# A two-layer feature-crossing tower: gathers over 15 slabs, fields turned a quarter later, one chunk used two quarters ahead, folds moved

### What does this kernel compute?

```python
# B = 2048 rows, M = 39 fields, D = 16, S1 = S2 = 128
def _cin_layer(x0, xk, W, b):
    out = jnp.einsum('bhd,bmd,shm->bsd', xk, x0, W) + b[None, :, None]
    return jax.nn.relu(out)

e = jnp.stack([tbl_0[ids[:, 0]], ..., tbl_38[ids[:, 38]]], axis=1)   # (2048, 39, 16)
x1 = _cin_layer(e, e, W1, b1)
x2 = _cin_layer(e, x1, W2, b2)
z = jnp.concatenate([x1.sum(axis=-1), x2.sum(axis=-1)], axis=-1)
h = jnp.concatenate([z, dense_ctx], axis=1)
h = jnp.maximum(h @ W_top1 + b_top1, 0.0)
h = jnp.maximum(h @ W_top2 + b_top2, 0.0)
y = h @ W_top3
```

### What was edited?

The next tile's 39 gathers stand in 15 of a tile's slabs (24 in slabs 7 to 15, 15 in slabs 0 to 5 of the next tile) in place of 13. The fields are copied, turned and kept a quarter later in the tile (slabs 6 and 7), and the rest's pairs are made in the third quarter, their load standing behind the first quarter's spread. Chunk 0 is made in a quarter's third slab and used in its fourth, for the quarter after next. Folds 1, 2, 0 and the last steps stand later, and the four steps that add 512 elements a partition become three, of 1024, 512 and 512.

```diff
-FOLDS = QDIMS + 5
+FOLDS = QDIMS + 4
-FIELDS_AT = (0, 2, 4)
-TURN_AT = (0, 3, 2)
-KEEP_AT = (0, 3, 4)
-FIRST_FIELDS_AT = (1, 3, 4)
-FIRST_TURN_AT = (2, 0, 2)
-FIRST_KEEP_AT = (2, 0, 4)
-LATER_AT = (1, 4)
-SOONER_AT = (1, 4)
+FIELDS_AT = (1, 2, 4)
+TURN_AT = (1, 3, 2)
+KEEP_AT = (1, 3, 4)
+LATER_AT = (3, 4)
+SOONER_AT = (3, 4)
-PAIRS_AT = {(3, 9): (2, 0), (0, 1): (1, 1), (0, 3): (1, 2), (0, 6): (1, 3), (1, 1): (1, 4), (1, 3): (1, 5)}
-USE_AT = {(0, 6): (1, 0), (1, 1): (1, 1), (1, 4): (1, 2), (1, 6): (1, 3), (1, 8): (1, CHUNKS),
+PAIRS_AT = {(2, 1): (2, 0), (0, 1): (1, 1), (0, 3): (1, 2), (0, 6): (1, 3), (1, 1): (1, 4), (1, 3): (1, 5)}
+USE_AT = {(3, 7): (2, 0), (0, 6): (1, 1), (1, 4): (1, 2), (1, 6): (1, 3), (1, 8): (1, CHUNKS),
           (2, 2): (1, 4), (2, 5): (1, 5)}
-REST_AT = (1, 2, 1)
-REST_HIGH_AT = (1, 2, 5)
-REST_LOW_AT = (2, 1, 9)
+REST_AT = (2, 2, 9)
+REST_HIGH_AT = (2, 3, 4)
+REST_LOW_AT = (2, 3, 9)
-FOLD_AT = {(0, 3): [1], (1, 3): [2], (2, 3): [3], (2, 6): [4, 5], (2, 9): [6], (3, 1): [7],
-           (3, 3): [8], (3, 6): [0]}
+FOLD_AT = {(0, 6): [1], (1, 6): [2], (2, 3): [3], (2, 6): [4], (3, 1): [5], (3, 3): [6], (3, 6): [7, 0]}
-P2_AT = (1, 1, 9)
+P2_AT = (0, 3, 9)
-GATHER_SLAB = 3
-FIRST_TABLES = 13
-LAST_SLAB = 6
-FIRST_GATHER_SLAB = 7
+GATHER_SLAB = 7
+EARLY_SLABS = 6
+LATE_TABLES = 24
+FIRST_TABLES = 20
...
                     write_fields(t + 1)
+                    spread_fields(t + 1, 0)
                     load_rest(t + 1)
-                    for q in range(QUARTERS - 1):
-                        spread_fields(t + 1, q)
-                        copy_rest(t + 1, q)
+                    spread_fields(t + 1, 1)
+                    copy_rest(t + 1, 0)
+                    copy_rest(t + 1, 1)
+                    spread_fields(t + 1, 2)
+                    copy_rest(t + 1, 2)
...
-                        if first and i < LAST_SLAB:
+                        if i < EARLY_SLABS and not last:
+                            begun = FIRST_TABLES if first else LATE_TABLES
+                            for f in range(begun + (FIELDS - begun) * i // EARLY_SLABS,
+                                           begun + (FIELDS - begun) * (i + 1) // EARLY_SLABS):
                                 gather(f, idx)
...
-                    into, lane = [(0, 2), (1, 3), (0, 1), (0, 4)][step - QDIMS]
-                    nc.vector.tensor_tensor(out=folded[:, :, S2 * into:S2 * (into + 1)],
-                                            in0=folded[:, :, S2 * into:S2 * (into + 1)],
-                                            in1=folded[:, :, S2 * lane:S2 * (lane + 1)],
+                    n, lane = [(2, 2), (1, 1), (1, 4)][step - QDIMS]
+                    nc.vector.tensor_tensor(out=folded[:, :, 0:S2 * n], in0=folded[:, :, 0:S2 * n],
+                                            in1=folded[:, :, S2 * lane:S2 * (lane + n)],
                                             op=ALU.add).then_inc(fold_step, 1)
```

More of the change, by code:

```diff
@@ L86 @@
 LOW_AT = {(0, 9): (1, 2), (1, 1): (1, 3), (1, 6): (1, 4), (1, 9): (1, 5)}
-REST_AT = (1, 2, 1)
-REST_HIGH_AT = (1, 2, 5)
-REST_LOW_AT = (2, 1, 9)
-FIRST_REST_AT = (2, 2, 6)
-FIRST_REST_HIGH_AT = (2, 3, 0)
-FIRST_REST_LOW_AT = (2, 3, 3)
+REST_AT = (2, 2, 9)
+REST_HIGH_AT = (2, 3, 4)
+REST_LOW_AT = (2, 3, 9)
+FIRST_REST_AT = (2, 3, 6)
+FIRST_REST_HIGH_AT = (3, 0, 0)
+FIRST_REST_LOW_AT = (3, 0, 3)
 HEAD_ORDER = [2, 3, 4, 5, 0, 1]
-FIRST_PAIRS_AT = {(0, 3): (1, 2), (0, 6): (1, 3), (0, 9): (1, 4), (1, 1): (1, 5), (1, 3): (1, 0), (1, 6): (1, 1)}
+FIRST_PAIRS_AT = {(0, 3): (1, 2), (0, 6): (1, 3), (0, 9): (1, 4), (1, 1): (1, 5), (1, 3): (1, 0), (1, 6): (1, 1),
+                  (3, 3): (2, 0)}
 FIRST_USE_AT = {(1, 2): (1, 2), (1, 4): (1, 3), (1, 6): (1, 4), (1, 8): (1, 5), (2, 0): (1, 0), (2, 2): (1, 1),
@@ L115 @@
               (3, 1, 6): ("dense", 2), (3, 2, 1): ("dense", 3)}
-GATHER_SLAB = 3
-FIRST_TABLES = 13
-LAST_SLAB = 6
-FIRST_GATHER_SLAB = 7
+GATHER_SLAB = 7
+EARLY_SLABS = 6
+LATE_TABLES = 24
+FIRST_TABLES = 20
 BLOCK_FIELDS = P // DIM
-LAST_TABLES = FIELDS - FIRST_TABLES
 def chunk_at(places, first_places, here, first_quarter):
@@ L528, in _ @@
             write_fields(1)
+            spread_fields(1, 0)
             load_rest(1)
-            spread_fields(1, 0)
             spread_fields(1, 1)
@@ L614, in tile @@
                         i = QDIMS * q + d
-                        from_slab = FIRST_GATHER_SLAB if first else GATHER_SLAB
-                        if i == from_slab and not last:
+                        if i == GATHER_SLAB and not last:
                             pool.wait_ge(gathered, (t + 1) * (16 * FIELDS))
@@ L628, in tile @@
                             add_more(t - 1, QUARTERS - 1, QDIMS - 1)
-                        if first and i < LAST_SLAB:
-                            for f in range(FIRST_TABLES + LAST_TABLES * i // LAST_SLAB,
-                                           FIRST_TABLES + LAST_TABLES * (i + 1) // LAST_SLAB):
+                        if i < EARLY_SLABS and not last:
+                            begun = FIRST_TABLES if first else LATE_TABLES
+                            for f in range(begun + (FIELDS - begun) * i // EARLY_SLABS,
+                                           begun + (FIELDS - begun) * (i + 1) // EARLY_SLABS):
                                 gather(f, idx)
-                        if i >= from_slab and not last:
-                            j, late_slabs = i - from_slab, SLABS - from_slab
-                            for f in range(FIELDS * j // late_slabs, FIELDS * (j + 1) // late_slabs):
+                        if i >= GATHER_SLAB and not last:
+                            j, slabs = i - GATHER_SLAB, SLABS - GATHER_SLAB
+                            for f in range(LATE_TABLES * j // slabs, LATE_TABLES * (j + 1) // slabs):
                                 gather(f, idx)
@@ L643, in _ @@
             add_more(TILES - 1, QUARTERS - 1, QDIMS - 1)
-            pool.wait_ge(gathered, TILES * 16 * FIELDS)
+            pool.wait_ge(gathered, (TILES - 1) * (16 * FIELDS) + LATE_TABLES * 16)
         @block.scalar
@@ L797, in tile @@
                                 copy_act_fields(1)
-                            if (q, d, g) == (FIRST_FIELDS_AT if first else FIELDS_AT) and not last:
+                            if (q, d, g) == FIELDS_AT and not last:
                                 copy_fields(t + 1)
@@ L805, in tile @@
                                 copy_act_fields(0)
-                            if (q, d, g) == (FIRST_KEEP_AT if first else KEEP_AT) and not last:
+                            if (q, d, g) == KEEP_AT and not last:
                                 keep_fields_t(t + 1, second=first)
@@ L1223, in tile @@
                                               nth=1 if first and q + lead == 1 else None)
-                            if (q, d, g) == (FIRST_TURN_AT if first else TURN_AT) and not last:
+                            if (q, d, g) == TURN_AT and not last:
                                 turn_fields(t + 1)
```

### Where does the old version spend its time?

The page is one execution under the profiler, slowest core; times in us unless marked ns, Lnnn a source line. Parts: engine busy times, 40 slices in busy tenths (PEclk is TensorE's granted clock), DMA queues, the critical chain, the costliest instruction groups (busy, mean ns, idle before and its releaser), DMA issues.

```text
span 2286.7 us, 45285 instructions
## 1 busy us (share of the span) xinstructions
PE 2143.4 (94%) x9089; PEld 1681.7 (74%) x9089; DVE 1933.3 (85%) x5325; ACT 1903.9 (83%) x6628; POOL 1275.8 (56%) x1198
## 2 busy tenths in 40 slices
PE   0799999999999999999999999999999999998998
PEld 0577777777777777777777777777777777776775
DVE  1689799888888988988998898989889888987983
ACT  1688788888898888888888888988888888887894
POOL 7576465656746465664646556465656646564220
PEclk9999999999999999999999999999999999999999
DMA  3788888898988888898888989988888998888670
GB/s 98 162 154 186 185 172 184 171 186 174 188 189 168 184 168 186 176 188 190 169 183 171 187 169 188 193 168 186 176 184 167 185 193 175 181 176 175 129 145 1
DMA packets 173740, 389.43 MB, mean 170 GB/s; under 512 B 32305, under 2 KB 57953, under 8 KB 173361
## 3 DMA queue, kind: packets, MB, share of 16 engines
q0 software_dynamic: 94944, 273.94, 65.9%
q1 hardware_dynamic: 78160, 112.92, 17.0%
q10 hardware_dynamic: 434, 0.79, 0.1%
HBM read 99.03 MB, written 7.35 MB: 47 GB/s over the span
## 4 chain that ended last, share of the span: by engine, by line
PE 56%; DMA 17%; DVE 9%; issue 6%; SPq 6%; ACT 3%; POOL 2%; DVEq 1%; ACTq 0%; POOLq 0%
PE parts L1214 16%; PE parts L1216 14%; PE parts L1215 14%; DMA rest_other<-spread_from 6%; DMA lanes<-lanes 5%; DVE lanes L1069 5%; PE x_sum L1178 3%; DMA other<-spread_from 2%; PE x_sum L1173 2%; PE x_sum L1175 2%; PE x_sum L1174 2%; SPq L377 2%; DMA spread_from<-fields_t 2%; POOL rows L572 2%; DVE folded L949 2%
## 5 line engine op out<-in xcount | busy, mean ns | idle before, releaser
L1214 PE MATMUL parts<-w_high,x_high 128*128 128x512 f32 (+1 forms) x2560 | 1060.0, 414 | 67.7 <-DVE lanes L1069 60.8
L1069 DVE SCALAR_TENSOR_TENSOR lanes<-parts,act_fields,lanes 128x128 f32<-128x128 f32 x3328 | 952.7, 346 | 144.4 <-PE parts L1216 141.8
L779 ACT ACTIVATE scaled<-parts,act_fields 128x128 f32<-128x128 f32 x3072 | 875.4, 391 | 155.4 <-PE parts L1216 142.9
L1215 PE MATMUL parts<-w_low,x_high 128*128 128x512 f32 (+1 forms) x2560 | 989.6, 387 | 3.1 <-issue 3.1
L1216 PE MATMUL parts<-w_high,x_low 128*128 128x512 f32 (+1 forms) x2560 | 990.8, 387 | 0.0
L779 ACT ACTIVATE lanes<-parts,act_fields 128x128 f32<-128x128 f32 x3072 | 872.1, 406 | 122.2 <-PE parts L1216 114.9
L572 POOL DMA_INDIRECT rows<-tbl,idx x663 | 791.5, 1194 | 203.1 <-issue 199.5
L1214 PEld LDWEIGHTS parts<-w_high,x_high 128*128 128x128 f32 x2560 | 482.1, 188 | 249.2 <-DVE lanes L1069 125.7
L601 POOL DMA_DIRECT2D lanes<-scaled x256 | 244.0, 953 | 648.2 <-ACT scaled L779 582.1
L1215 PEld LDWEIGHTS parts<-w_low,x_high 128*128 128x128 f32 x2560 | 482.6, 189 | 113.3 <-issue 30.3
L1216 PEld LDWEIGHTS parts<-w_high,x_low 128*128 128x128 f32 x2560 | 481.9, 188 | 100.3 <-issue 3.3
(11 more groups left out here) (118 smaller groups left out, 842.9 us busy)
## 6 DMA issues: line engine op xcount, KB each, us to landing
lanes<-scaled POOLq DMA_DIRECT2D x256, 768.0 KB, 7.5
lanes<-lanes POOLq DMA_DIRECT2D x256, 256.0 KB, 7.0
other<-spread_from SPq DMA_DIRECT2D x189, 234.0 KB
one<-spread_from SPq DMA_DIRECT2D x128, 234.0 KB
rows<-tbl,idx POOLq DMA_INDIRECT x663, 2.3
rest<-rest_high SPq DMA_DIRECT2D x126, 64.0 KB, 7.9
other<-spread_from SPq DMA_DIRECT2D x63, 66.0 KB
rest<-rest_low SPq DMA_DIRECT2D x63, 64.0 KB, 8.4
```

The lines of the kernel that those rows point to most:

```text
L779: last_one = nc.scalar.activation(into, parts[:, g % BANKS, S2 * j:S2 * (j + 1)], ACT.Copy, scale=act_fields[:, m, i:i + 1])
L1069: nc.vector.scalar_tensor_tensor(out=into, in0=part, scalar=scale, in1=into if made else b2_rows[:], op0=ALU.mult, op1=ALU.add).then_inc(t ...
L1214: nc.tensor.matmul(into, high, w2_high[:, w], start=True, stop=False)
L1215: nc.tensor.matmul(into, high, w2_low[:, w], start=False, stop=False)
```

### What were the times without the change?

| | |
|---|---|
| median of 3 runs | 2289.04 us (2285.45 to 2289.38) |
| profiled execution, its own time | 2288.72 us |
| span of its trace | 2286.7 us |
| TensorE matmul busy | 2143.4 us (94%) |
| VectorE busy | 1933.3 us (85%) |
| ScalarE busy | 1903.9 us (83%) |
| GpSimd busy | 1275.8 us (56%) |
| chain that ended last | PE 56%, DMA 17%, DVE 9%, issue 6%, SPq 6%, ACT 3% |

### What was expected?

TensorE was taken to bound the loop, standing still for VectorE to free PSUM banks (60.8 us in 85 waits). The terms 20 + 7 - 3 gave 24 us gained: 2265 us, range 2240 to 2292, faster 0.68.

### What happened to the run time?

New time over old: 1.094, so slower.

The changed kernel takes 2503.39 us (median of 4 runs, 2497.99 to 2507.35) against 2288.51 us before: a ratio of 1.094, 95% interval 1.0916 to 1.0964. The profiled execution took 2504.86 us, its span is 2502.9 us. Over the last twelve intervals, ScalarE's copy of the next tile's gathered fields comes every 148.7 us on average, against 133.1 us before; this is the time of a tile.

A forecast was written before the change was run, and what follows sets the result against it.

The forecast's parts named there:

- Made a quarter later, but loaded behind the spread, they should be nearly in time; of this I count 7 us.: VectorE's waits for the rest's rows, 34.5 us in 16 tiles, 2.2 us each: 7 us of them gained.
- way to the other side: Spread lands later than 706, VectorE waits 3 us for chunk 0 in 15 tiles, rest's wait kept: about 2300 us; slower 0.19.
- The gathers ... are off the path: 0.: The moved gathers, and the merged fold with one instruction fewer a quarter, were claimed to change nothing: 0 us.
- The stops' own length as the price.: Waits of TensorE and VectorE were counted in us of waiting; the prediction has no term for the clock.
- 20 us for the shorter burst: Behind the split of x1, VectorE's burst is 0.60 us shorter in 64 quarters: 38 us at most, 20 us gained.
- 3 us lost in all for chunk 0's rows: Fields' write done near 691.5, a quarter later, leaves the spread until about 706 for chunk 0: 3 us lost.

### Why was the prediction wrong?

The prediction was 2265 us, 24 us faster; the kernel became 215 us slower. **The main cause is the rest's rows, which land too late for their new place.** The rest is the group of 18 field pairs whose rows are loaded for themselves. Turning the fields one quarter later starts their path (write to DRAM, spread back, pairs, halves, copies) 33 us later, while the rest's pairs are due about 0.8 slab more than a quarter later (from the head of the second quarter's third slab to the end of the third quarter's). 0.8 slab is about 6.6 us (a slab was 133.1 / 16 = 8.3 us). In the two tiles read, VectorE was ready for the rows 21.7 us after the fields' write was issued in the kernel before, and 29.4 us after it in the changed one. But loaded behind the 1280 KB of the spread, the last row landed 39.8 us after that issue (1032.23 to 1072.02), where it took 23.4 us before (651.87 to 675.27). So it comes some 10 us too late in place of 1.7, and VectorE waits 130.1 us in 16 tiles, between the split of x1 and the fourth slab's first bank, where TensorE stops behind it. With this wait alone taken away, the loads left in place, the kernel took 2348.8 us instead of 2503.4: 155 us less, where the whole change had cost 215.

- *"Made a quarter later, but loaded behind the spread, they should be nearly in time; of this I count 7 us."* This is the step that failed. It took the rest's 2.2 us a tile from the trace before and gave it a quarter more, without subtracting the quarter by which its rows were written later, and without a landing time for a load that queues behind the spread. The place was also worse: before, the wait of 34.5 us stood at the head of a quarter's third slab; now it stands behind the split of x1, right ahead of the terms that free the fourth slab's first bank. The prediction's way to the other side did name this wait, but left it at the 2.2 us a tile that it had before, beside 3 us a tile for chunk 0; it was 8.1 us a tile. (By its own terms that way comes to 2289 - 20 + 45 = 2314 us, not to about 2300.)
- *"The gathers ... are off the path: 0."* Wrong as well. The last gathers moved from slab 15, three slabs before the copy of the fields in slab 2 of the next tile, to slab 5, one slab before the copy in slab 6; and each slab's gathers are issued only when ScalarE has finished that slab. ScalarE waited 72.2 us in 15 tiles, and TensorE 61.0 us behind ScalarE. With the gathers two slabs sooner and nothing else, which gives the three slabs back, the kernel took 2411.4 us, 92 us less.
- *The stops' own length as the price.* No term held the clock. Behind a stop the granted clock was 0.51 to 0.62 for 4 to 5 us, some 2 us lost each time; in all TensorE's matmuls took 46.5 us longer.
- *20 us for the shorter burst: a fold taken away from behind the split of x1, where TensorE waits for VectorE.* Right in size and in place: folds and chunk 0 alone, in the kernel before, gained 18 us, and TensorE's waits that begin within 5 us of a split fell from 26.4 us in 48 to 3.4 us in 12. The reading under it was too large: it put all 60.8 us of TensorE's waits there, nearly 1 us in each quarter, and 26.4 us stood there. It also counted 64 quarters, but in the third quarter of each tile the change puts the rest's pairs into the fold's place, which leaves 48. And in sum these waits did not shrink (64.6 us in 39, before 60.8 us in 85), since two of over 10 us came in, both in the first 401 us, behind single late loads.
- *3 us lost in all for chunk 0's rows, which the spread brings.* The changed kernel has no such wait tile by tile, because the spread goes first; with the rest loaded first it was 7.1 us in each of 15 tiles (2447.6 us). In these two orders one of the two loads is late.

Both waits, for the rest and for the gathers, taken away together gave 2278.6 us: 225 us less than the changed kernel and so a little under the kernel before, but not the 247 that the two gave alone, since then a third piece of the same path was late, the copies of the rest's halves (49.5 us of TensorE's waits). With the rest's matmul five groups later as well it was 2235.6 us, 2.1% under the kernel before. These two, and the one that took 2348.8 us, leave out the rest's products from the second tile on, so they show what the change would give if the rest's rows were never late; they are no kernels to use. In the tiles read, the rest's rows had landed 21.4 us after their last load was issued, against 10.6 us before. What part of that is due to the spread in the same queue, and what to the accumulating transfers beside it, was not separated. The Trainium skill, "DMA: Bandwidth & Descriptors", section "Queues, rings and completion order", says that one DMA engine consumes the descriptors of a ring in order, though a later one may finish its write before an earlier one; the traces agree so far that whichever of the two loads is issued second is the one waited for (130.1 us for the rest, 106.7 us for chunk 0's rows).

### What carries over to other kernels?

When a step that starts a chain of transfers is moved later, write down for every consumer behind it the new start, the landing time behind what is now ahead of it in the queue, and the place where it is due; the slack that counts is the difference, not the consumer's own shift. Prefetches issued behind a wait for another engine's work can go out no sooner than that work ends: here, one slab ahead of their use, they cost 92 us. What a wait costs hangs on where it stands: VectorE's 106.7 us of waits in front of chunk 0 cost 99 us of the kernel's time (2447.6 us against 2348.8 with neither wait), its 130.1 us between the split of x1 and the next bank 155 us. And a long stop of TensorE cost here about two microseconds more than it lasted.

### What did the runs show of the hardware?

The rest's eight loads, 288 KB in all, were waited for until 10.6 us after their last issue without the spread's 1280 KB ahead of them and until 21.4 us with it, in one tile each; the wait itself was 2.2 and 8.1 us a tile on average. TensorE's granted clock was 0.51 for the 5.3 us behind a stop of 4.1 us, and over the whole execution 0.945, against 0.995 before; in the kernel with the three late pieces out (the rest's rows, the gathers, the copies of the rest's halves) it was 0.995 again. So the lower mean clock came with the stops and went with them.
